# Reordering the V projections and the window scores inside each attention group

**Trace summary.** How to read it: one execution, slowest core, us unless ns; L and a number is a source line. 1 busy time by engine, 2 the same in 40 slices (tenths; PEclk the granted TensorE clock), 3 DMA queues, 4 the chain that set the end, 5 groups by cost and what they waited for, 6 DMA issues and landing times.

```text
span 6758.1 us, 81926 instructions; the slowest of 8 cores (6749.7 to 6758.1 us)
## 1 busy us (share of the span) xinstructions
PE 5950.5 (88%) x31241; PEld 2955.7 (44%) x31241; DVE 963.6 (14%) x2389; ACT 648.1 (10%) x1080; POOL 168.9 (2%) x207
## 2 busy tenths in 40 slices
PE   5035557769999999999999999999999999999998
PEld 3023334444444444444444444444444444455555
DVE  3024445541001000200020011001100200020000
ACT  0000000001000101110010101010101111011000
POOL 1000000110000000000000000000000000000000
PEclk8567778879999999999999999999999999999999
DMA  9999980114444444444444435444444444433332
GB/s 137 116 123 124 124 115 26 35 44 150 153 153 153 152 155 150 153 155 154 150 155 150 151 136 169 155 150 153 155 154 151 154 153 151 154 119 125 119 125 108
DMA packets 180211, 914.02 MB, mean 135 GB/s; under 512 B 20144, under 2 KB 20208, under 8 KB 102784
## 3 DMA queue, kind: packets, MB, share of 16 engines
q1 hardware_dynamic: 156672, 738.27, 32.1%
q0 software_dynamic: 23168, 170.52, 16.3%
HBM read 975.29 MB, written 126.35 MB: 163 GB/s over the span
## 4 chain that ended last, share of the span: by engine, by line
PE 84%; another core or an unknown queue 6%; DVE 4%; issue 2%; DMA 2%; POOL 1%; ACT 1%; DVEq 0%; POOLq 0%; ACTq 0%; SPq 0%
PE Z L843 52%; PE Z L882 7%; PE Z L797 6%; PE Z L783 6%; PE Z L602 3%; PE Z L852 2%; PE Z L633 2%; PE Z L659 2%; PE Z L531 1%; POOL a_xm L546 1%; PE Z L403 1%; PE Z L503 1%; DMA p_w12r<-w1s 1%; PE Z L750 1%
## 5 line engine op out<-in xcount | busy, mean ns | idle before, releaser
L843 PE MATMUL Z<-f_bT,p_wbig 128*128 128x512 bf16 x8192 | 1827.8, 379 | 2.3 <-DMA p_wbig<-h2s 2.1
L843 PE MATMUL Z<-f_aT,p_wbig 128*128 128x512 bf16 x8192 | 1826.8, 379 | 3.0 <-DMA p_wbig<-h1s 3.0
L843 PEld LDWEIGHTS Z<-f_aT,p_wbig 128*128 128x128 bf16 x8192 | 801.4, 98 | 970.3 <-issue 5.8
L843 PEld LDWEIGHTS Z<-f_bT,p_wbig 128*128 128x128 bf16 x8192 | 800.9, 98 | 970.9 <-issue 8.3
L897 DVE TENSOR_SCALAR f_o3T<-Z,p_s 128x512 f32<-128x512 f32 (+1 forms) x64 | 49.1, 768 | 4066.0 <-PE Z L882 3447.2
L783 PE MATMUL Z<-f_lnfm,p_w12r 128*128 128x512 bf16 x2048 | 500.4, 381 | 14.9 <-DMA p_w12r<-w1s 14.5
L797 PE MATMUL Z<-f_lnfm,p_w12r 128*128 128x512 bf16 x2048 | 498.3, 380 | 13.4 <-DVE f_ost L915 8.3
L403 PE MATMUL Z<-p_idf,a_lntm 128*128 128x128 f32 x264 | 83.6, 423 | 478.9 <-DVE a_lnfm L407 228.2
L882 PE MATMUL Z<-f_aT,p_wbig 128*128 128x512 bf16 x2048 | 457.9, 379 | 1.1 <-DVE f_o3T L897 1.1
L863 ACT ACTIVATE f_aT<-Z,p_sh 128x512 bf16<-128x512 f32 (+1 forms) x256 | 179.3, 700 | 1649.6 <-PE Z L843 1396.8
L863 ACT ACTIVATE f_bT<-Z,p_sh 128x512 bf16<-128x512 f32 (+1 forms) x256 | 179.3, 700 | 1585.2 <-PE Z L843 1341.5
(11 more groups left out here) (93 smaller groups left out, 2539.2 us busy)
## 6 DMA issues: line engine op xcount, KB each, us to landing
p_wbig<-h1s SPq DMA_DIRECT2D x256, 1024.0 KB, 5.3
p_wbig<-h2s SPq DMA_DIRECT2D x256, 1024.0 KB, 5.6
p_w12r<-w1s SPq DMA_DIRECT2D x256, 256.0 KB, 2.8
p_w12r<-w2s SPq DMA_DIRECT2D x256, 256.0 KB, 2.8
p_wbig<-w3s SPq DMA_DIRECT2D x64, 1024.0 KB, 5.3
h1s<-h1b POOLq DMA_DIRECT2D x8, 4096.0 KB, 311.9
h2s<-h2b POOLq DMA_DIRECT2D x8, 4096.0 KB, 130.9
a_x<-x_ext POOLq DMA_DIRECT2D x33, 512.0 KB, 66.1
```

Of the source, the lines that this page charges most:

```text
L843: N0=N0: e.matmul(zb[:, 0:N0], wbig[ws][:, ic * 128:ic * 128 + 128], src[:, ic * TPMAX:ic * TPMAX + N0], start=(ic == 0), stop=(ic == NHC ...
```

**Old kernel.**

| | before |
|---|---|
| time, median of 2 runs | 7075.52 us (7020.38 to 7130.66) |
| profiled execution, own time | 6759.63 us |
| its span, slowest core | 6758.1 us |
| spans of the 8 cores | 6749.7 to 6758.1 us |
| mean granted TensorE clock of the 8 cores | 0.936 to 0.939 |
| TensorE busy | 5950.5 us (88%) |
| VectorE busy | 963.6 us (14%) |
| ScalarE busy | 648.1 us (10%) |
| GpSimd busy | 168.9 us (2%) |

**Computes.**

```python
def attn(x, Wq, bq, Wk, bk, Wv, bv, Wo, bo):      # x: (4, 8192, 1024)
    q, k, v = x @ Wq + bq, x @ Wk + bk, x @ Wv + bv
    idx_j = windows of 128 tokens, one every 64 tokens
    scores = einsum('bwqd,bwkd->bwqk', q[:, idx_j], k[:, idx_j]) / sqrt(64)
    out_w = einsum('bwqk,bwkd->bwqd', softmax(scores), v[:, idx_j])
    out = scatter_add of out_w to its tokens / counts
    return out @ Wo + bo

def ffn(x, ...):                                   # 1024 -> 4096 -> 4096 -> 4096 -> 1024
    h = silu(x @ w1.T * w1_s) * (x @ w2.T * w2_s)
    h = gelu(h @ h1.T * h1_s)
    h = gelu(h @ h2.T * h2_s)
    return h @ w3.T * w3_s

x = x + attn(layernorm(x), ...)
x = x + ffn(layernorm(x), ...)
```

**Modification.** In each group the V projection moves behind the scores of the first two windows, and the shifted V projection behind the scores of all windows. The softmax transposes are issued in two places, after the V projection and after the shifted one, instead of after each window's scores. No instruction is added or removed. The record of the last reader of the normalised features is taken after the shifted projection.

```diff
         v_war = out_last_v.get(g - 2)
-        for it, t in enumerate(tiles):
+
+        def v_proj():
+          for it, t in enumerate(tiles):
             for oh in range(2):
...
-        v_ev[g % 2] = ve
-        for w in ([4 * (g - 1) + 3] if g >= 1 else []) + \
+          v_ev[g % 2] = ve
+
+        def vs_proj():
+          for w in ([4 * (g - 1) + 3] if g >= 1 else []) + \
                 ([4 * g + 1] if (g < 16 and 4 * g + 1 <= NW - 1) else []):
...
             vs_ev[slot] = ve2
-        lnfm_last_pe[g] = mmlast
-        for j in WOG[g]:
+
+        wjs = WOG[g]
+        for idx, j in enumerate(wjs):
             window_scores(j)
-            transpose_upto(j - 2)
+            if idx == min(1, len(wjs) - 1):
+                v_proj()
+                transpose_upto(j - 1)
+        vs_proj()
+        lnfm_last_pe[g] = (pe, pe.n)
+        transpose_upto(wjs[-1] - 1)
         if OTG[g]:
             transpose_upto(2 * OTG[g][-1] + 1)
```

**After the run.** Change in run time: -0.46%.

| | before | after |
|---|---|---|
| time, median of all runs | 6763.86 us (42 runs) | 6733.86 us (43 runs) |
| ratio, after to before | | 0.9954, 95% interval 0.994 to 0.9968 |
| profiled execution, slowest core | 6758.1 us | 6725.0 us |
| TensorE busy | 5950.5 us | 5919.0 us |
| mean granted TensorE clock | 0.936 to 0.939 | 0.941 to 0.942 |

The change makes the kernel 0.46% faster, 31 us (6763.86 us times 0.0046), by its interval between 22 and 41 us. The time of before is now 6763.86 us, from 42 runs of which 27 lie between 6756 and 6767 us, and not the 7075.52 us of the two runs shown ahead of the prediction. In about two fifths of all executions of either kernel one die, seldom both, shows a lower granted clock and the time is longer, as by their length in those two runs, so every ratio here compares executions without it, and traces are read on cores whose die was free of it.

A forecast was written before the change was run, and what follows sets the result against it. It took full DMA engines and the spill queue to bound attention until about 985 us, and TensorE's order after that. Waits of 30.8 us removed minus 5.5 us added gave 25 us off 7075 us: 7050 us, between 6960 and 7115 us.

The forecast's parts named there:

- The level: Whole kernel: 7050 us after the change, 25 us or 0.4% off a base of 7075 us, between 6960 and 7115 us.
- The size of the change: Attention stage from 985 us on: 30.8 minus 5.5, 25 us saved, 0.4%; within 2% either way: 94%.
- nothing is saved while DMA is full: Attention up to about 985 us: savings turn into longer waits for the queue of conversions and xms spills; counted as nothing.
- The waits taken away: TensorE from 985 us: 23.1 us for softmax, 6.1 us for the exponential, 1.6 us for a copy, 30.8 us, all covered.
- those put in: Third scores wait for the last V eviction in their own bank: 0.69 us, eight times, 5.5 us.
- The way to a slower kernel: VectorE in two softmax chains returns V banks late; 4 us lost in each of 17 groups, 7145 us; over 2% slower: 3%.

**Why the time was missed and the change was sized about right.**

**The level was wrong.** I predicted 7050 us and a range of 6960 to 7115 us; the kernel takes 6733.86 us. The step that failed is the base from which the gain was subtracted: I took the median of two timed runs, 7075.52 us, though the profiled execution of the same kernel had taken 6759.63 us. 42 runs of the kernel before have a median of 6763.86 us, and 27 of them lie within 6756 to 6767 us. The base was 312 us too high, and the forecast with it 316 us. Two timed runs that differ by 110 us, and a third execution 260 us below both, say that the level is open, and the range should have reached down to 6730 us.

**The size of the change was nearly right, in part by luck.** Expected was 25 us less, measured are 31 us less (ratio 0.9954, interval 0.994 to 0.9968), and in the traces 31.3 us from group 9 to the first FFN matmul.

**The main cause, shown:** in the last eight attention groups, where the DMA engines are nearly idle (share 0.11), TensorE no longer stands at the scores and transposes waiting for the softmax on VectorE and ScalarE, because the two V projections now run meanwhile; and as its work is less broken up, more of it runs at the full clock. In this stretch, in the mean of the eight cores, the waiting falls by 18.9 us (148.3 to 129.4 us) and the busy time of the same matmuls by 12.4 us (374.0 to 361.6 us), together 31.3 us. With the new order in groups 9 to 16 alone the stretch took 490.6 us, as with the full change (491.0 us; 522.3 us before).

**That nothing is saved while DMA is full was right.** I had counted no gain in the first nine groups, where the DMA engines are full and GpSimd waits for its spills. With the new order in groups 0 to 8 alone the ratio was 1.0003 (0.9992 to 1.0015). In the kernel after, 26.7 us of waits behind the softmax are gone there and 34 us more, in the mean of the cores, are spent at the first transposes of a group; GpSimd waited as long as ever for the spill of `xms` (321.4 us for 321.8 us between 600 and 1000 us), which took 81.5 us to land in the kernel before. With most of the weight conversions left out a spill landed in 3.1 us, and the same reordering was worth 66 us instead of 31 us. The Trainium skill, "DMA: Bandwidth & Descriptors", section "Two DMAs through the same engine are not ordered", states that the descriptors of one queue on one DMA engine start in order; these landing times, 81.5 us behind conversions on GpSimd's queue and 3.1 us without them, fit it. They don't prove it: no run here separates the order in the queue from DMA engines that the conversions keep full.

**The waits taken away were right, those put in were not.** The sum took away 30.8 us of waits behind the softmax and put 5.5 us in. The following figures are of one core of each kernel. The 30.8 us at the scores and transposes did go. The 5.5 us of new waits, for the V eviction in the bank of the third scores, measured 5.6 us. Left out were the copy ahead of the second output tile (4.1 us, 0.4 us before), now late because it stands behind the last shifted V eviction, and 1.9 us at a bank of the transposes and at the last outputs. Small shifts elsewhere, up and down, took another 0.6 us. So the waits fell by 19.0 us and not by 25 us.

**The term that was missing is the clock,** 12.4 us in the mean of the cores, 11.4 us on these. I summed idle time only and held the durations of the matmuls fixed. The matmuls of the output tiles took 31.6 us before and 19.5 us after, the softmax transposes 10.3 and 6.2 us; the Q projection went the other way, 52.8 to 61.2 us, so a part of the low clock was only moved. Two errors, 6 us too much and 11 us too little, left the sum near the truth; that is luck.

**The two moves can't be priced one by one.** With the V projection moved alone the stretch was 8.9 us shorter, with the shifted one alone 3.2 us (both measured on another chip), with both 31.3 us. Alone, the shifted one saved 6.8 us of waiting, and its matmuls took 3.6 us longer: one such projection ran at a granted clock of 0.80, right behind the broken-up scores. Only with both moves are the short pieces, two scores or two transposes each, set between blocks of 6.9 us.

**The way to a slower kernel did not happen.** I had named one: VectorE, busy with two softmax chains, gives back the V banks late and holds up the next group. VectorE did do both softmax chains ahead of the V evictions, but it gave the banks back in time: at the transposes behind them TensorE waited 1.1 us in eight groups.

What was not isolated: which pause of a group brings the clock down in the kernel after, where the second half of the Q projection takes 5.32 us in six of seven groups and 3.65 us in the other. Nor is it shown what slows the groups under the conversions, the order in GpSimd's queue or DMA engines that are full.

**What to carry to other kernels.**

Independent dense matmuls belong between a short matmul and the first one that needs its result from other engines, and the pieces in between should be small and alternate with the blocks: moving one of two blocks brought 3 to 9 us here, both brought 31 us. With one block moved alone, the low clock stayed at half of the output tiles or fell on the moved block. Before counting such a gain, mark the part of the kernel where another resource sets the pace and count nothing there; nine of 17 groups gave nothing. And take the level of a time from all executions at hand, the profiled one too, when the timed ones disagree.

**What the runs showed of the hardware that was not expected.**

- The granted clock of TensorE makes 12.4 of the 31.3 us of this gain. An output tile of 24 matmuls took 1.8 us in a stretch with a mean clock of 0.54 and 1.1 us at 1.00, with no wait inside it in either.
- The low clock can be moved rather than removed: with only the shifted V projection moved, the 32 matmuls of it took 8.70 us at 0.80 instead of 7.07 us at 1.00. With both moved it still shows in the second half of the Q projection, 32 matmuls in 5.32 us instead of 3.65 us.
- A transfer of 512 KB from GpSimd's queue took 81.5 us (median) to land behind the conversions and 3.1 us without them, in the same place of the program.
